# A causal attention stage with PSUM banks of their own for its first and last projections, and a short routing program merged into the stage behind it

## The chip, the core and the metric

One core of a Trainium2 chip runs the whole program. The metric is the device time of one execution in microseconds (us), the median of three runs. PE is the matrix engine (TensorE), PEld its weight loads, DVE the vector engine, ACT the scalar engine, POOL the general engine (GpSimd), SP the engine that issues most transfers. PSUM is the accumulator memory of PE, in banks of 512 float32 per partition.

## The reference, cut to what matters

```
x = L0_attn_x                                          # (8, 1024, 256) float32
x = layernorm(x + attn(x))                             # 16 heads of 16, causal
x = layernorm(x + ffn(x))                              # local and routed attention

def attn(x):
    xn = layernorm(x) * ln_g + ln_b
    q, k, v = split(xn @ w_qkv.T + b_qkv)
    probs = softmax(causal(q @ k.T) * scale / 0.1) * clip(sigmoid(xn @ w_ent.T + b_ent), 0.1, 2)
    return ((probs @ v) @ w_out.T + b_out) * 0.1

def ffn(x):
    light = window_attention(rmsnorm(x))               # windows of 128 tokens, 8 heads of 64
    for (token, num) in ((q_token, 256), (kv_token, 512)):
        s = x @ token                                  # (8, 1024) scores of a route
        a, b = 0, -s
        for _ in range(50):                            # coordinate descent
            a = log(num * 9/8) - logsumexp(s + b); b = -relu(s + a)
        scores = exp(s + a + b); sel, idx = top_k(scores, num)
    heavy = attention(x[idx_q], x[idx_kv])             # over the routed tokens
    return light + scatter(heavy, idx_q)
```

## The kernel before

**Three stages, two programs between.** `causal_attention` computes the first layer and writes its normed rows to DRAM (`x1_scratch`). `descent_start` is a short program (block) of its own that prepares the descent's first bounds and issues the loads of the next stage. `feed_forward` holds the local (window) stage, in whose iterations the descent and the top-k search run, and the routed stage. A block ends only when all its engines have reached its end, SP's queue of transfer issues among them.

**The causal stage** works in units of 8 heads of one sample: 16 units, two (`hg` 0 and 1) for each of 8 samples `b`. Every engine runs the same list of steps, (b, hg) = (-1,0), (-1,1), (0,0), ... (7,1), (8,0), each of 96 beats. In a step three units overlap: `main` (transposed scores psT, exponentials on ACT, values psO), `ahead` (the scores psS of the next unit, of which DVE takes row maxima) and `proj` (the projections of the unit after that). The order in a step is written by hand in slot lists: `XT_SLOT` (four transposes of the normed rows, "xt"), `PJ_SLOT` (four projections, "pj": halves of q and k), `V_SLOT`, `AT_SLOT` (transposes of the attention's output, "at"), `Y_SLOT` (four output projections, "y"), `OT_SLOT`. All of these tasks share one PSUM bank, `psM`: PE's `misc` first waits for the evacuation of the task before (`task_before`). The first step has nothing but xt and pj, the last (8,0) nothing but the end of the last unit, at and y (the fill and the tail of the stage).

A projection is split into three bfloat16 parts: ACT writes the high part (L505), DVE the rest (L691), ACT the middle part (L512), POOL the low part (L446). When all four are done SP writes `qp` and `kp` to `part_scratch` in DRAM (L321, L322; beat `PARTS_OUT`), and when these have landed it reads them back in the layout of heads, 12 transfers for heads 0 to 3 (`stacks(0)`, L336 and L338) and 12 for heads 4 to 7 (`stacks(1)`), each of 128 KB. The scores (L832) of a unit wait for its first 12.

In the fill DVE computes the moments of sample 0 and normalizes its rows (L569, 8 instructions), while POOL sets three rows of `ks` to one (L413, 2 memsets). In a step with y, the DVE work of a pair of tiles goes by a `stage` that is a distance in beats behind its `Y_SLOT`: 2 sum with the residual (L706), 3 moments (L711), 5 aggregates (L716), 7 the norm (L726), behind POOL's inverse root (L452, L454); POOL then multiplies the rows with both routing tokens (L462), ACT sums the products (L528), and stage 13 copies the sums into `scol` (L722). Where two stages fall on one beat, the loop's tuple gives the order:

```
for stage in (13, 7, 5, 3, 2):
    if not f["epi"] or n - stage not in Y_SLOT:
        continue
```

**Between the stages** `descent_start` makes constants on POOL (L955 to L969), transposes `scol`, and takes the maximum over each sample on DVE and PE in three round trips, while SP issues 7 loads of local weights and two of rows (L887 to L897) and then 10 of the routed stage (L1092 to L1103).

**The local stage** begins with the scaling of the weights by gamma on DVE (L1597, L1598; PE waits for it at its first instruction), the squares on ACT (L1475), a root on POOL (L1430), the row scales on DVE (L1602 to L1615), and PE's pieces: two transposes (L1902), evacuated by ACT and DVE (L1480, L1620), then Q0 to Q3, K0 to K3, V0 to V3 (L1912). 64 iterations follow.

Of the kernel before, what the change touches and what calls it, by code (L numbers as in the profile page):

```python
# [7 lines left out]
P = 128  # L8
# [46 lines left out]
def causal_attention(nc, x, ln_g, ln_b, w_qkvT, b_qkv, w_ent, b_ent, w_outT, b_out, toks_in, stat_dram, part_dram, x1_dram, scol):  # L55

    with ExitStack() as ctx:
# [10 lines left out]
        ident = sb("ident", [P, P])  # L68
# [49 lines left out]
        orec = sb("orec", [P, 4, 4])  # L118

# [3 lines left out]
        psM = pb("psM", [P, 512])  # L123
        mT = psM[0:PARTS * 4 * NT, 0:P // 2].bitcast(BF16)
# [55 lines left out]
        s_dot = sem("s_dot")  # L180
        s_out = sem("s_out")
# [19 lines left out]
        PARTS_OUT = {0: 45, 1: 33}  # L201
# [85 lines left out]
        def _(sp):  # L287
# [23 lines left out]
            def step(b, hg, mid):  # L311
# [3 lines left out]
                def parts_out():  # L315

                    need(sp, pj_lo, 4 * (u + 2) + 4)
                    need(sp, pj_mid, 4 * (u + 2) + 4)
                    for half in range(2):
                        need(sp, stk[1 - hg][half], 192 * ((b + 1) if hg == 0 else (b + 2)))  # L320
                    sp.dma_start(part_dram[0].rearrange("c p t -> p c t"), qp[:]).then_inc(pt_out, 16)  # L321
                    sp.dma_start(part_dram[1].rearrange("c p t -> p c t"), kp[:]).then_inc(pt_out, 16)  # L322

                def stacks(half):

                    if half == 0:
                        need(sp, pt_out, 32 * (u + 3))
                        if mid or u >= 0:
                            need(sp, sc, BEATS * (u + 1))
# [27 lines left out]
                for n in range(BEATS):  # L357
                    if f["main"] and n == M1_SLOT + 1:
                        maxima(u, 1)
                    if f["proj"] and n == PARTS_OUT[hg]:  # L360
                        parts_out()
# [9 lines left out]
                if f["proj"]:  # L371
                    stacks(1)
# [5 lines left out]
        def _(pool):  # L378
# [26 lines left out]
            def step(b, hg, mid):  # L405
                f = flags(b, hg, mid)
                u = 2 * b + hg
                for n in range(BEATS):
                    if not mid and (b, hg, n) == (-1, 0, 0):
                        need(pool, rstd_ready, 1)  # L410
# [44 lines left out]
                    if f["epi"] and n - 9 in Y_SLOT:  # L455
# [4 lines left out]
                        need(pool, s_dot, 2 * ROUTES * i)  # L460
                        for route in range(ROUTES):
# [6 lines left out]
        def _(act):  # L468
            act.wait_ge(w_first, 16 * FIRST)

            def step(b, hg, mid):
                f = flags(b, hg, mid)
                u = 2 * b + hg
                for n in range(BEATS):
# [16 lines left out]
                    if f["pre"] and n - 1 in XT_SLOT:  # L491
# [4 lines left out]
                        act.activation(xnT[:, kt, 512 * half:512 * half + 512], psM[:], ACT.Identity,  # L496
                                       bias=bcol[:, kt:kt + 1], scale=gcol[:, kt:kt + 1]).then_inc(xt_out, 1)
                    if f["proj"] and n - 2 in PJ_SLOT[hg]:
# [4 lines left out]
                        if k == 0:  # L503
                            need(act, pt_out, 32 * (u + 2))
# [422 lines left out]
def descent_start(nc, scol, d, load_next):  # L927

    with ExitStack() as ctx:
        def sb(name, shape, dt=F32):  # L930
            return ctx.enter_context(nc.sbuf_tensor(name, shape, dt))
# [1249 lines left out]
```

## Time and profile before

| | |
|---|---|
| runs | 2644.53, 2644.81, 2646.18 us; median 2644.81 |
| the profiled execution's own time | 2644.79 us |
| its span, first to last instruction | 2643.1 us (1.7 us lie outside) |
| mean granted clock of PE | 0.964 |
| busy over the span | PE 89%, DVE 69%, ACT 56%, POOL 24% |
| causal stage | 0 to 1419.3 us; its fill up to the first scores at 74.9, its tail from about 1385 |
| `descent_start` | 1419.6 to 1439 us |
| local and routed stages | from 1439 us |

The busy shares are averages over stages with different limits. Where PE is busy nearly all the time, work on other engines hardly counts; where it stands idle, the wait that ends last sets the time.

### The profile page before, as it was taken

Reading aid. Unit: us, or ns where it says so; the run is one execution under the profiler, and the core shown is the slowest. Engines: PE = TensorE matmul, PEld = TensorE weight load, DVE = VectorE, ACT = ScalarE, POOL = GpSimd, SP = SyncE. Lnnn points to the kernel's source line nnn. Section 1 sums busy time; section 2 is a strip of 40 time slices with the busy share of each in tenths; the row PEclk is TensorE's granted clock in tenths of the full one; section 3 lists DMA queues with packets and bytes.
Section 4 is the critical chain, followed back from the end, with each engine's and each line's share of the span. In section 5 each row is a group of like instructions: output and inputs, shape, how many; then the busy total and the mean of one; then the engine's idle time right before and its main releaser. Section 6 shows DMA issues by size and latency. Waiting matters only on the chain. (4 is left out here: it accounts for less than half of the span.)

```text
span 2643.1 us, 42660 instructions
## 1 busy us (share of the span) xinstructions
PE 2345.7 (89%) x14763; PEld 1288.4 (49%) x14763; DVE 1825.4 (69%) x5268; ACT 1469.7 (56%) x3287; POOL 643.9 (24%) x563
## 2 busy tenths in 40 slices
PE   2789999999999999999983999999999969999992
PEld 0334445444454444445432566666666644554451
DVE  3777788787887878877812567676667844566674
ACT  1066666666766666666672466665664224555551
POOL 3100121211203112120212122222222143445413
PEclk9799999999999999999995999999999989999996
DMA  3734353444453453443304000000000012234313
GB/s 91 104 66 73 63 90 66 101 78 87 79 77 80 70 103 68 66 86 54 54 21 119 17 9 17 9 17 9 17 9 9 1 62 75 68 83 102 81 41 84
DMA packets 125718, 159.18 MB, mean 60 GB/s; under 512 B 22658, under 2 KB 83501, under 8 KB 125408
## 3 DMA queue, kind: packets, MB, share of 16 engines
q1 hardware_dynamic: 116288, 141.66, 26.7%
q0 software_dynamic: 9216, 14.78, 2.8%
q8 instruction: 120, 1.97, 0.3%
q14 instruction: 94, 0.77, 0.1%
HBM read 105.18 MB, written 61.74 MB: 63 GB/s over the span
## 5 line engine op out<-in xcount | busy, mean ns | idle before, releaser
L536 ACT ACTIVATE pf<-psT 128x512 f32<-128x512 f32 (+3 forms) x1536 | 671.8, 495 | 373.9 <-PE psT L844 267.9
L626 DVE CUSTOM_DVE_ANT_0 psS<-psS,mask_qk 128x128 f32<-128x128 f32 (+3 forms) x1024 | 495.1, 498 | 206.0 <-PE psS L832 204.7
L832 PE MATMUL psS<-ks,qs 96*128 96x512 bf16 (+3 forms) x1536 | 506.5, 335 | 53.6 <-DMA ks<-part_scratch 24.2
L841 PE MATMUL psT<-qs,ks 99*128 99x512 bf16 (+3 forms) x1536 | 491.5, 329 | 18.0 <-ACT pf L536 14.2
L629 DVE TENSOR_REDUCE m<-psS 128x1 f32<-128x512 f32 x512 | 350.0, 684 | 54.7 <-PE psS L832 53.3
L832 PEld LDWEIGHTS psS<-ks,qs 96*128 96x128 bf16 x1536 | 150.9, 98 | 283.1 <-issue 77.9
L815 PE MATMUL psO<-pf,vx 128*32 128x512 f32 (+3 forms) x3072 | 288.8, 494 | 0.0
L1439 POOL TENSOR_TENSOR l_pn<-l_pr,l_rs 128x1024 f32<-128x1024 f32 x64 | 121.3, 1896 | 549.2 <-DVE l_rs L1636 549.1
L844 PE MATMUL psT<-mask_kq,ident_b 128*128 128x128 bf16 x1024 | 223.6, 220 | 0.0
L841 PEld LDWEIGHTS psT<-qs,ks 99*128 99x128 bf16 x1536 | 150.4, 98 | 137.3 <-ACT pf L536 89.9
L1407 POOL DMA_INDIRECT chosen_scratch<-h_xb,rowT x128 | 127.8, 999 | 121.4 <-DVE h_xb L1797 77.5
L1813 DVE TENSOR_REDUCE h_nm<-h_psS 128x1 f32<-128x512 f32 x128 | 82.3, 684 | 99.5 <-PE h_psS L2056 99.5
L790 PE MATMUL psM<-xnT,wqk 128*128 128x512 f32 x256 | 137.8, 623 | 9.1 <-DVE rest L691 5.4
L815 PEld LDWEIGHTS psO<-pf,vx 128*32 128x32 f32 x3072 | 80.1, 109 | 132.8 <-issue 76.7
L626 DVE DVE_READ_ACCUMULATOR2_ANT m<- 128x1 f32 x1024 | 143.6, 140 | 0.0
L844 PEld LDWEIGHTS psT<-mask_kq,ident_b 128*128 128x128 bf16 x1024 | 101.0, 99 | 68.2 <-issue 1.3
L1499 ACT ACTIVATE l_pT<-l_psP 128x512 f32<-128x512 f32 x128 | 69.5, 595 | 114.9 <-PE l_psP L1948 113.7
L1988 PE MATMUL l_psYZ<-l_wo,l_aT 128*128 128x256 f32 x512 | 126.1, 390 | 4.6 <-DVE l_aT L1754 4.2
L1624 DVE TENSOR_REDUCE l_nmax<-l_psS 128x8 f32<-128x1024 f32 x64 | 78.3, 1223 | 65.7 <-PE l_psS L1924 65.7
L1912 PE MATMUL l_psX<-l_xhT,l_wkv 128*128 128x512 f32 x256 | 123.0, 605 | 0.0
L1912 PE MATMUL l_psX<-l_xhT,l_wq 128*128 128x512 f32 x256 | 121.9, 611 | 0.9 <-DVE l_xhT L1620 0.9
L1988 PEld LDWEIGHTS l_psYZ<-l_wo,l_aT 128*128 128x128 f32 x512 | 97.9, 194 | 49.8 <-issue 21.5
(253 smaller groups left out, 4087.2 us busy)
## 6 DMA issues: line engine op xcount, KB each, us to landing
qs<-part_scratch SPq DMA_DIRECT2D x192, 128.0 KB, 6.8
ks<-part_scratch SPq DMA_DIRECT2D x192, 128.0 KB, 7.3
part_scratch<-qp SPq DMA_DIRECT2D x16, 768.0 KB, 3.6
part_scratch<-kp SPq DMA_DIRECT2D x16, 768.0 KB, 5.2
xin<-in_L_attn_x_dram SPq DMA_DIRECT2D x8, 1024.0 KB, 12.9
xres<-in_L_attn_x_dram SPq DMA_DIRECT2D x8, 1024.0 KB, 15.6
x_scratch<-xn SPq DMA_DIRECT2D x32, 256.0 KB, 2.1
l_xu<-x_scratch SPq DMA_DIRECT2D x16, 512.0 KB, 3.9
```

Of the source, the lines that this page charges most:

```text
L536: act.activation(pf[:, m % RING, h, 0:w], psT[:, n % 3, 0:w], ACT.Exp, scale=SCALE).then_inc(ex, 1)
L626: v.tensor_tensor_reduce(out=psS[:, n % 3, 0:w], in0=psS[:, n % 3, 0:w], in1=mask_qk[:, 512 - w:512], scale=1.0, scalar=-3e38, op0=ALU.add ...
L629: v.tensor_reduce(m2[:, i, j, c:c + 1], psS[:, n % 3, 0:w], AX.X, ALU.max).then_inc(mx, 1)
L790: last = pe.matmul(psM[:], wqk[:, part, col:col + P], xnT[:, part, 512 * half:512 * half + 512], start=part == 0, stop=part == 1)
L815: last = pe.matmul(psO[VP * h:VP * h + VP, a - 512 * c:512], vx[g][:, j, 4 * qd + h, :], pf[:, pm % RING, h, 0:w], start=j == 0, stop=j == ...
L832: pe.matmul(psS[:, n % 3, 0:w], qs[g1][0:QK_ROWS, i, P * j:P * j + P], ks[g1][0:QK_ROWS, i, a:a + w], start=True, stop=True).then_inc(sc, 1)
L841: last = pe.matmul(psT[:, n % 3, 0:w], ks[hg][:, i, P * j:P * j + P], qs[hg][:, i, a:a + w], start=True, stop=not diag)
L844: last = pe.matmul(psT[:, n % 3, 0:P], ident_b[:], mask_kq[:], start=False, stop=True)
L1407: pool.indirect_dma_start(out=chosen[b][:, :], out_offset=bass.IndirectOffsetOnAxis(ap=rowT[:, at:at + 1], axis=0), in_=xb[b % 2][:, c, :] ...
L1439: pool.tensor_tensor(pn[:], l_pr[:], l_rs[:, 1, :].unsqueeze(2).to_broadcast([P, FH, P]), ALU.mult).then_inc(s_n, 1)
L1912: last = pe.matmul(out, lhs, rhs, start=kt == 0, stop=kt == KT - 1)
L1988: last = pe.matmul(psY, l_aT[:, ft, :], lw_o[:, ft, :], start=ft == 0, stop=ft == FT - 1)
```

## The change

1. Banks: `fill_bank` and `tail_bank` give the four xt and the four pj of the first step, and the four at and the four y of the last, one bank each (`psS`, `psT`, `psO` are idle there). PE no longer waits for the task before.
2. `qp` and `kp` go out in two halves of 512 columns, in every step, at an earlier and at the old beat. In the first step `stacks(1)` waits until the first 12 transfers have landed.
3. POOL's memsets of `ks` move from the start of the first step to its beat 46, behind the last low part.
4. ACT runs one small activation as soon as its inputs are there.
5. The order of DVE's stages on one beat changes in all steps with y; in the last step POOL and ACT do the products and sums of one route, DVE those of the other (the new stage 9).
6. `descent_start` is gone. Its instructions stand in the local stage, between the pieces; `ident` is taken over from the causal stage. The loads are issued in the local block: the four of w_q and w_kv by ACT, the rest by SP, the second rows ahead of w_o. The scaling by gamma comes behind the first row scales (`folded`).

```
+        def fill_bank(kind, k):
+            if kind == "xt":
+                return (psS[:, 0, :], psS[:, 1, :], psS[:, 2, :], psO[:])[k]
+            return (psT[:, 0, :], psT[:, 1, :], psT[:, 2, :], psM[:])[k]
+        def tail_bank(kind, k):
+            if kind == "at":
+                return (psS[:, 0, :], psS[:, 1, :], psS[:, 2, :], psT[:, 0, :])[k]
+            return (psT[:, 1, :], psT[:, 2, :], psO[:], psS[:, 0, :])[k]
+        def own_bank(kind, b, hg):
+            if (b, hg) == (-1, 0):
+                return kind in ("xt", "pj")
+            return b == B and kind in ("at", "y")
+        def bank_of(kind, b, hg, k):
+            if not own_bank(kind, b, hg):
+                return psM[:]
+            return fill_bank(kind, k) if b < 0 else tail_bank(kind, k)
...
-        PARTS_OUT = {0: 45, 1: 33}
+        PARTS_OUT = {0: (35, 45), 1: (22, 33)}
...
+                def parts_out(half):
+                    need(sp, pj_lo, 4 * (u + 2) + 2 * half + 2)
+                    need(sp, pj_mid, 4 * (u + 2) + 2 * half + 2)
...
+                    cols = slice(512 * half, 512 * half + 512)
+                    sp.dma_start(part_dram[0].rearrange("c p t -> p c t")[:, :, cols], qp[:, :, cols]).then_inc(pt_out, 16)
+                    sp.dma_start(part_dram[1].rearrange("c p t -> p c t")[:, :, cols], kp[:, :, cols]).then_inc(pt_out, 16)
...
                 if f["proj"]:
+                    if not mid and (b, hg) == (-1, 0):
+                        need(sp, stk[0][0], 192)
                     stacks(1)
...
-                    if not mid and (b, hg, n) == (-1, 0, 0):
-                        need(pool, rstd_ready, 1)
+                    if not mid and (b, hg, n) == (-1, 0, 46):
+                        need(pool, pj_lo, 4)
                         for g in range(2):
                             need(pool, k_ones, g)
                             pool.memset(ks[g][QK_ROWS:QK_ROWS + PARTS, :, :], 1.0).then_inc(k_ones, 1)
...
-                        for route in range(ROUTES):
+                        for route in range(ROUTES if b < B else 1):
                             pool.tensor_tensor(prod[:, route, :, :], ...
...
             act.wait_ge(w_first, 16 * FIRST)
+            act.activation(warm[:], bcol[:, 0:1], ACT.Identity)
...
-                    for stage in (13, 7, 5, 3, 2):
+                    for stage in (13, 5, 3, 2, 7, 9):
...
+                        elif stage == 9:
+                            if b == B:
+                                need(v, y_done, 2 * e + 2)
+                                for tt in (2 * k, 2 * k + 1):
+                                    v.tensor_tensor_reduce(out=prod[:, 1, tt % 2, :], in0=xn[:, tt, :], in1=toks[:, 1, :], scale=1.0,
+                                                           scalar=0.0, op0=ALU.mult, op1=ALU.add,
+                                                           accum_out=sr[:, 1, tt:tt + 1]).then_inc(s_last, 1)
...
-                    if part == 0:
+                    to = bank_of(kind, b, hg, k)
+                    if part == 0 and not own_bank(kind, b, hg):
                         prev = task_before(b, hg, mid, n)
...
+    def load_weights(self, act, wq, wkv):
+        for kt in range(KT):
+            rows = slice(P * kt, P * kt + P)
+            act.dma_start(self.w_q[:, kt, :], wq[rows, :]).then_inc(self.w_in, 16)
+            act.dma_start(self.w_kv[:, kt, :], wkv[rows, :]).then_inc(self.w_in, 16)
...
-def descent_start(nc, scol, d, load_next):
...
         @block.sync
         def _(sp):
+            load_next(sp)
             local_loads(sp)
...
+            load_weights(act)
             squares(0)
...
+            first_bounds()
             scales(0)
             scaled_rows(0)
+            folded()
+            row_bounds()
             empty(0, PIECES[:2])
             scales(1)
             scaled_rows(1)
-            empty(0, PIECES[2:10])
+            empty(0, PIECES[2:6])
+            bounds_out()
+            empty(0, PIECES[6:10])
...
-            pieces(0, PIECES[:10])
+            pe.transpose(psYZ[:, 0:P], scol[:].rearrange("p r t -> p (r t)"), d.ident[:]).then_inc(i_ps, 1)
+            pieces(0, PIECES[:2])
+            pe.wait_ge(i_v, 2)
+            pe.transpose(psYZ[0:1, P:2 * P], cmax, d.ident[:]).then_inc(i_ps, 1)
+            pe.wait_ge(l_made_v, 2 * KT)
+            pieces(0, PIECES[2:6])
+            pe.wait_ge(made_c, 11)
+            pe.wait_ge(i_v, 4)
+            pe.matmul(psZ, bmax, one, start=True, stop=True).then_inc(i_ps, 1)
+            pieces(0, PIECES[6:10])
```

`first_bounds` is a copy and a maximum on DVE, `row_bounds` a maximum over 128 and a copy on one partition, `bounds_out` a copy of one column; `folded` is the old scaling of the weights, behind the same wait for all seven loads of `w_in`, w_o among them.

## Rows read from the trace of the kernel before

**Rows 1.** The page: span, and busy tenths of PE in 40 equal slices.
```profile
span 2643.1 us, 42660 instructions
...
PE   2789999999999999999983999999999969999992
```

**Rows 2.** Timeline from 0: start us, us, engine, line, operation, idle before and releaser.
```profile
12.11 16.04 DVE L569 TENSOR_SCALAR xn<-xin,mv,rstd 128x256 f32<-128x256 f32 x8 [2.06 <-POOL rstd L401]
12.13 13.93 POOL L413 MEMSET ks<- 3x8192 bf16 x2
...
27.00 1.09 PE L767 MATMUL psM<-ident,xn 128*128 128x128 f32 x4 [27.00 <-DVE xn L569]
...
36.30 3.75 PE L790 MATMUL psM<-xnT,wqk 128*128 128x512 f32 x4 [0.92 <-ACT xnT L496]
...
50.74 0.69 ACT L505 ACTIVATE kp<-psM,bqk 128x512 bf16<-128x512 f32 x1 [1.41 <-PE psM L790]
...
52.24 0.63 ACT L512 ACTIVATE kp<-rest 128x512 bf16<-128x512 f32 x1 [0.82 <-DVE rest L691]
...
54.12 0.38 SPq L321 DMA_DIRECT2D part_scratch<-qp  x1
...
59.76 0.33 SPq L336 DMA_DIRECT2D qs<-part_scratch  x1
```

**Rows 3.** Timeline from 48 us: the first scores of the kernel.
```profile
74.88 2.16 PE L832 MATMUL psS<-ks,qs 96*128 96x128 bf16 x6 [24.18 <-DMA ks<-part_scratch]
```

**Rows 4.** One line, L569: duration ns min/median/max, first and last start.
```profile
L569 DVE TENSOR_SCALAR xn<-xin,mv,rstd x8: 395/402/7093, 12.1 to 27.7; 128x256 f32<-128x256 f32 x8
```

**Rows 5.** One line, L338, 657 to 663 us: six of twelve transfers issued alone.
```profile
L338 SPq DMA_DIRECT2D ks<-part_scratch x6: 425/426/608, 657.8 to 662.7; - x6
...
DMA to landing us min/median/max: 3.9/6.9/9.9
```

**Rows 6.** Timeline, 686 to 692 us: a step with y in the middle.
```profile
686.06 0.73 DVE L726 TENSOR_SCALAR xn<-xn,mv,rstd 128x256 f32<-128x256 f32 x2
...
686.71 0.69 DVE L706 SCALAR_TENSOR_TENSOR xn<-psM,xres 128x512 f32<-128x512 f32 x1
...
689.47 0.42 ACT L528 ACTIVATE junk<-prod 128x256 bf16<-128x256 f32 x1 [1.82 <-POOL prod L462]
...
691.60 0.28 PE L841 MATMUL psT<-qs,ks 99*128 99x256 bf16 x1 [0.97 <-ACT pf L536]
```

**Rows 7.** Groups of instructions, 1385 to 1419.5 us: count, busy us, mean ns, idle before.
```profile
L462 POOL TENSOR_TENSOR prod<-xn,toks 128x512 f32<-128x512 f32 x8 | 10.1, 1278 | 3.6 <-ACT junk L528 1.9 <-DVE xn L726 1.7
...
L767 PE MATMUL psM<-ident,AO 128*128 128x128 f32 x16 | 3.9, 390 | 3.0 <-ACT AOT L518 2.1 <-DVE AO L616 0.9
...
L711 DVE BATCH_NORM_STATS2 stats<-xn 128x6 f32<-128x256 f32 x8 | 3.0, 418 | 0.1
...
L726 DVE TENSOR_SCALAR xn<-xn,mv,rstd 128x256 f32<-128x256 f32 x8 | 2.9, 409 | 6.1 <-POOL rstd L454 6.1
```

**Rows 8.** Timeline, 1385 to 1450 us: tail, block between, start of the local stage.
```profile
1393.97 3.75 PE L797 MATMUL psM<-wo,AOT 128*128 128x256 f32 x8 [0.78 <-ACT AOT L518]
...
1419.03 0.24 DVE L722 COPY scol<-sr 128x8 f32<-128x8 f32 x2 [4.43 <-ACT junk L528]
...
1419.57 0.36 SPq L887 DMA_DIRECT2D l_xu<-x_scratch  x1
...
1439.11 0.65 DVE L1597 TENSOR_SCALAR l_wq<-l_wq,l_gamma 128x512 f32<-128x512 f32 x1 [14.54 <-PEq L929]
...
1441.45 0.17 DVE L1702 MEMSET r_zero<- 128x128 f32 x1
...
1445.18 1.94 PE L1902 MATMUL l_psX<-r_ident,l_xh 128*128 128x128 f32 x8 [20.81 <-DVE l_xh L1615]
...
1448.00 2.90 PE L1912 MATMUL l_psX<-l_xhT,l_wq 128*128 128x512 f32 x3 [0.87 <-DVE l_xhT L1620]
```

**Rows 9.** One line, L897: the load of w_o in the block between, issued at 1423.0.
```profile
DMA to landing us min/median/max: 7.2/7.2/7.2
```

More of the change, by code:

```diff
@@ L503, in step @@
                         if k == 0:
-                            need(act, pt_out, 32 * (u + 2))
-                        act.activation((kp if isk else qp)[:, 0, 512 * half:512 * half + 512], psM[:], ACT.Identity,
+                            need(act, pt_out, 64 * (u + 2))
+                        act.activation((kp if isk else qp)[:, 0, 512 * half:512 * half + 512], bank_of("pj", b, hg, k), ACT.Identity,
                                        bias=bqk[:, 2 * isk + hg:2 * isk + hg + 1]).then_inc(pj_hi, 1)
@@ L517, in step @@
                         need(act, at_ps, 4 * (b - 1) + k + 1)
-                        act.activation(AOT[:, kt, 512 * half:512 * half + 512], psM[:], ACT.Copy).then_inc(at_out, 1)
+                        act.activation(AOT[:, kt, 512 * half:512 * half + 512], bank_of("at", b, hg, k), ACT.Copy).then_inc(at_out, 1)
                     if f["epi"] and n - 11 in Y_SLOT:
@@ L522, in step @@
                         e = 4 * (b - 1) + k
-                        need(act, s_prod, ROUTES * (e + 1))
+                        need(act, s_prod, ROUTES * (e + 1) if b < B else ROUTES * 4 * (B - 1) + k + 1)
                         if k == 0:
                             need(act, s_out, ROUTES * (b - 1))
-                        for route in range(ROUTES):
+                        for route in range(ROUTES if b < B else 1):
                             for c in range(2):
@@ L766, in misc @@
                         for t in range(4):
-                            last = pe.transpose(psM[:, P * t:P * t + P], src[:, 4 * half + t, P * kt:P * kt + P], ident[:])
+                            last = pe.transpose(to[:, P * t:P * t + P], src[:, 4 * half + t, P * kt:P * kt + P], ident[:])
                     elif kind == "ot":
@@ L789, in misc @@
                         col = H * isk + P * hg
-                        last = pe.matmul(psM[:], wqk[:, part, col:col + P], xnT[:, part, 512 * half:512 * half + 512],
+                        last = pe.matmul(to, wqk[:, part, col:col + P], xnT[:, part, 512 * half:512 * half + 512],
                                          start=part == 0, stop=part == 1)
@@ L796, in misc @@
                         for kt in range(KT):
-                            last = pe.matmul(psM[:, H * part:H * part + H], AOT[:, kt, tok:tok + P], wo[:, kt, :],
+                            last = pe.matmul(to[:, H * part:H * part + H], AOT[:, kt, tok:tok + P], wo[:, kt, :],
                                              start=kt == 0, stop=kt == KT - 1)
@@ L1103, in load_first, with feed_forward @@
         sp.dma_start(self.w_o[:], wo.rearrange("(f p) n -> p f n", p=P)).then_inc(self.w_in, 16)
-def feed_forward(nc, x1_dram, local, inputs, heavy, acc, rcol, d, rowT, backT, deltaT, chosen, routed_rows, out):
+def feed_forward(nc, x1_dram, local, inputs, heavy, load_weights, load_next, acc, scol, rcol, d, rowT, backT, deltaT, chosen, routed_rows, out):
     with ExitStack() as ctx:
```

168 lines of the change are left out of this document (74 added, 94 removed).

## The prediction, as put on record before the result was known

> **What bounds the kernel now.** I read the page first. Its row of PE's busy tenths [rows 1] shows a machine that is bound by PE nearly throughout, with three holes: the first two slices (66 us each), and slices 21 and 22 around 1400 us. The change works in these holes, so I left the chain of waits and went to the timelines there, then to single lines and groups for prices.
>
> In the fill, the first scores start at 74.88 us, after a wait of 24 us for a transfer [rows 3]. The reader is to see a chain with one link at a time [rows 2]: DVE normalizes from 12.11 for 16.04 us; PE's first transposes start at 27.00, the projections at 36.30, SP writes the parts at 54.12 and reads them back from 59.76. The first link is odd: 8 instructions with a median of 0.402 us, one of which took 7.093 [rows 4], beside two POOL memsets of 13.93 us together [rows 2]. 16.04 less 6 or 7 x 0.4 leaves the length of the two memsets: DVE stood still while POOL wrote.
>
> In the second hole the copy of the sums at 1419.03 ends the causal stage. From 1419.57 the short block runs, and DVE's first local instruction comes at 1439.11 after 14.54 us in which nothing but the block's end was awaited [rows 8]: its small computation was over by 1424.6 (1439.11 less 14.54), so SP's loads held the block open. PE's first projections start at 1448.00.
>
> The measured time of 2644.79 us of the profiled execution is its span of 2643.1 [rows 1] and 1.7 outside; the median of the runs is 2644.81, so the sum can be made against either.
>
> **The fill.** Without the memsets ahead of it, DVE's eight take 8 x 0.40 = 3.2 us, from 12.11 to 15.3 [rows 2, 4]. The first four transposes need only four tiles and run at 13.7 to 14.8; the other three groups need all eight. In banks of their own they follow each other at 1.09 us a group [rows 2], 15.3 to 18.6, and with the 0.92 us that PE waits for the last evacuation [rows 2] the projections start at 19.5, not at 36.30. ACT's first table load falls into the time in which DVE normalizes and costs nothing; without that cover it would stand in this chain, as now.
>
> The first projection took 3.75 us at 36.30 [rows 2]: four instructions at 0.94, which I read as PE at its lower clock level (1.2 of 2.4 GHz; half of it would do at the upper). In the changed kernel PE has worked from 13.7 on with small gaps. I take 3.0 us, to 22.5; bounds 1.9 and 3.75. Then ACT sets the pace: high part, DVE's rest, middle part take 2.13 us (50.74 to 52.24 + 0.63), and the 1.41 us for which ACT waited on PE before each high part [rows 2] goes three times, since PE has the next projection ready in another bank. The fourth high part starts at 22.5 + 3 x 2.13 = 28.9; from there to SP's write it is 54.12 - 50.74 = 3.38 us [rows 2]: 32.3, against 54.12. If PE stayed at the low level for all four, they would end at 34 and the write comes at 37.
>
> The write then has only the second half to move. Both parts whole took 59.76 - 54.12 = 5.64 us [rows 2]; half the bytes cost between half of it and all of it, 2.8 to 5.64. I take 3.8, since a part of it is latency: reads start at 36.1. From there to the first scores it was 74.88 - 59.76 = 15.1 us [rows 2, 3], with 24 transfers in the queue. The change holds the second 12 back, but 12 issued alone, the last at 662.7 after a first K at 657.8, landed 9.9 us later, 14.8 after it [rows 5]: the queue is served in order, and the wait gives the first 12 nothing. Scores start at 51.2: **23.5 us** gained (bounds 17 to 25). Behind the new wait SP has only the second 12 and the parts of step (-1,1); the second 12 land about 17 us later, before beat 48.
>
> The memsets now run from about 32.3 to 46.2, where DVE waits for the read-back: covered, with 5 us in hand. Without that cover DVE's maxima would stand still for what sticks out.
>
> **The steps in the middle.** Four transfers of parts for two cost SP two issues per step. The read-back is issued at the half of the step, and what is issued at 662.7 has landed by 672.6 [rows 5] while this step still runs at 691.6 [rows 6]: 19 us of cover; nothing.
>
> The order of the stages does cost. On three of four pairs DVE now sums the next pair (0.69 us) before the norm of this one [rows 6]: the norm, and with it POOL's product and ACT's sums, come 686.71 - 686.06 = 0.65 us later. ACT's queue is in order: it already waits 1.82 us for the product, and PE 0.97 us for the exponential queued behind [rows 6]. So a part of 7 x 3 x 0.65 = 13.7 us lands on PE. The first pairs have slack in the ring of three PSUM banks; PE in turn gets psM earlier by the same 0.65. Bounds: a gain of 2, a loss of 13.7; I take **2.5 us lost**, between, nearer to the gain since only one wait in four reaches PE in these rows.
>
> **The tail.** The four at lose their waits for the evacuation, 2.1 us [rows 7]: the first y starts at 1391.9 instead of 1393.97 [rows 8] and ends at 1395.6, still at the lower clock. Then POOL's products (2 x 1.28 us a pair [rows 7]) no longer set the pace, as half of them is gone; DVE does: sum 0.69, moments 2 x 0.42, norm 0.73 [rows 6, 7], aggregates some 0.35 (estimate), and the two products with sums of the other route, which no row shows. Bounds for these: the two moments over the same tile, 0.84, and POOL's pair, 2.56; I take 1.0, by the engine that it runs on. That is 3.6 a pair. Three pairs and the first 1.9 of the fourth are 12.7, and a wait for the second y of about 1.8: 1410.1. The last root, norm, product and two sums (1.1 + 0.7 + 1.3 + 1.0) and the copies give 1414.5 against 1419.27: 4.8. I take **4.5 us** (bounds 0.5, with products at 2.56, to 6).
>
> A lock would take from this. The Trainium skill (SBUF — State Buffer, Who interferes with whom) says that a DVE instruction with two SBUF inputs and a POOL instruction that reads SBUF exclude each other. The new stage 9 and POOL's product are such a pair; rows 4 show a lock, but for another pair of instructions. By that rule the last product would wait for stage 9, 1.0 us, and the tail gains 3.5, not 4.5.
>
> **The block between.** The local block now opens 0.3 us after the copies, as the short one did [rows 8]. Call it T; it was 1419.57, and Q0 came at T + 28.4 [rows 8]. Now nothing waits for the routed loads. Two paths meet at `folded`: the rows, squares, root, scales and transposes, 6.1 us from 1439.1 to 1445.18 [rows 8] behind a landing of rows at about T + 4; and the seven weight loads. w_o was issued at 1423.0 and landed 7.2 later [rows 9], T + 10.6, with everything before it; now the second rows (half a MB) are ahead of it as well, at most 1.2 us more: T + 11.8. The weights come last. Then folded 2.34 us (1439.11 to 1441.45), which stood off the path before, the row bounds 0.6 and the evacuation of the second transpose 0.75 (estimates, by DVE rows of such sizes): Q0 at T + 15.5. Gain 12.9; PE's three small instructions in between cost 0.5. **12.4 us** (bounds 10 to 14).
>
> ACT's four issues, some 2 us, lie before the rows land. The Trainium skill (DMA: Bandwidth & Descriptors, Issuing engines are not separate DMA queues) says that a second issuing engine saves only the time of issuing. By it the landing stays at T + 11.8; if ACT's transfers came in addition, the rows would be last, Q0 at T + 14, and the total 1.5 us better.
>
> **Sum.** 23.5 - 2.5 + 4.5 + 12.4 = 37.9 us; I round down to 37.5, for PE is cold a little longer after the earlier transposes: 2644.8 - 37.5 = 2607.3. Everything behind 51 us, and behind Q0, repeats the same work at PE's pace, so shifts are kept.
>
> **Rivals.**
> - *More is lost in the middle or to the clock.* All 21 products delay PE in full (11.2 us more than taken), or PE stays at its lower level through the fill (4.5 more): 2612 to 2619. For it speaks PE's wait in rows 6, against it the earlier psM.
> - *More is gained.* The first 12 reads land sooner with no others behind them, up to 6 us, or the order costs nothing: 2599 to 2603. Rows 5 speak against the first.
> - *The banks do nothing.* In the fill ACT's and DVE's chain keeps the old pace of 3.5 us, in the tail DVE's queue does: of the fill 11.8 us by the memsets, 1.3 of the table load (36.30 - 27.00 is 9.3, of which four rounds of 1.09 + 0.92 are 8.0) and 1.8 of the halves remain, with 12.4 and -2.5: 2620. Against it: ACT's wait for PE was the psM of the projection before.
> - *Slower.* The later products in the middle steps: a product that comes too late stops ACT, its exponentials, PE's T and with it the next maxima. To eat up 40 us, each of 21 would have to cost PE 1.9 us, three times its own delay, and 2.1 to end slower by 0.2%. Rows 6 show a stall of 0.97 for a wait of 1.82, so stalls are not multiplied but damped.
>
> **How the numbers follow.** Forecast 2607.3, its own range 2603 to 2612: 0.6. More lost 0.18, more gained 0.13, the banks do nothing 0.05, slower 0.02, no change 0.02. The range of 8 in 10 takes the more-gained cases to 2599 and the more-lost cases to 2618. 0.2% is 5.3 us, about what a measurement of this kernel tells from no change; all cases but the last two are faster by more.
>
> **What would show it.** In the changed trace: L569 about 3.2 us long in all; projections from 19 to 20; four high parts 2.1 apart; first scores at 50 to 52; memsets over before them. In a middle step the norm behind the sum, and ACT's wait for the product near 2.4 us. The copy into `scol` 27 to 29 us earlier than 1419; from there to Q0 some 16 us, with DVE waiting for w_o. The prediction is wrong if the memsets still stop DVE, if the loads issued by ACT land much later than T + 12, or if middle steps grow by more than 2 us each.

## The result, and the profile after

The changed kernel takes 2598.86 us (median of four runs, 2598.14 to 2599.88) against 2645.49 (2644.53 to 2646.75) beside it: a ratio of 0.9824, 95% interval 0.9807 to 0.9841, so 46.6 us faster. The forecast was 37.5 us less, 2607.3, in a range of 2599 to 2618 us. The span of the profiled executions fell from 2643.1 to 2598.2 us, by 44.9; why that is less than the 46.6 is taken up below.

**The fill.** The timeline of the changed kernel from 12 us, over all engines (start, duration, engine, line; in brackets the idle time before, and what ended it):

```profile
12.09 2.67 DVE L597 TENSOR_SCALAR xn<-xin,mv,rstd 128x256 f32<-128x256 f32 x8 [2.06 <-POOL rstd L428]
13.62 3.17 PE L806 MATMUL psS<-ident,xn 128*128 128x128 f32 x12 [13.62 <-DVE xn L597]
16.58 1.06 PE L806 MATMUL psO<-ident,xn 128*128 128x128 f32 x4
18.51 7.40 PE L829 MATMUL psT<-xnT,wqk 128*128 128x512 f32 x12 [0.87 <-ACT xnT L524]
22.33 0.69 ACT L533 ACTIVATE qp<-psT,bqk 128x512 bf16<-128x512 f32 x1 [3.87 <-PE psT L829]
...
28.42 0.67 ACT L533 ACTIVATE kp<-psM,bqk 128x512 bf16<-128x512 f32 x1
...
31.79 0.36 SPq L346 DMA_DIRECT2D part_scratch<-qp  x1
31.82 13.90 POOL L440 MEMSET ks<- 3x8192 bf16 x2
...
35.62 0.33 SPq L361 DMA_DIRECT2D qs<-part_scratch  x1
```

Against [rows 2]: DVE's eight take 2.67 us for 16.04; the projections start at 18.51 for 36.30; ACT's four high parts stand (28.42 - 22.33) / 3 = 2.03 us apart, without a wait for TensorE; the memsets run beside SP's transfers. The first scores start at 50.61 instead of 74.88 [rows 3].

**The tail.** TensorE's timeline after the change:

```profile
1363.36 1.53 PE L806 MATMUL psS<-ident,AO 128*128 128x128 f32 x12 [0.81 <-DVE AO L644]
1364.73 0.60 PE L806 MATMUL psT<-ident,AO 128*128 128x128 f32 x4
1366.17 3.72 PE L836 MATMUL psT<-wo,AOT 128*128 128x256 f32 x16 [0.84 <-ACT AOT L546]
1369.73 1.89 PE L836 MATMUL psO<-wo,AOT 128*128 128x256 f32 x8
1371.46 1.89 PE L836 MATMUL psS<-wo,AOT 128*128 128x256 f32 x8
```

The sixteen transposes run on without the gaps of [rows 7], and the first y takes half of the 3.72 us of the third row, not the 3.75 of [rows 8]. The windows (start and end; length; busy time and count of PE, PEld, DVE, ACT and POOL; granted clock as a share of 2.4 GHz; DMA share; GB/s) say why. First the kernel before, then the changed one:

```profile
1387.00:1390.00 3.00, 1.69 (x8) 1.08 (x8) 0.07 (x1) 0.96 (x2) 0.00 (x0) 0.77 0.01 3
1390.00:1402.00 12.00, 9.47 (x24) 6.48 (x24) 2.42 (x8) 1.42 (x3) 1.46 (x3) 0.50 0.00 1
```

```profile
1363.00:1366.00 3.00, 1.97 (x16) 1.73 (x16) 0.31 (x1) 1.95 (x4) 0.00 (x0) 1.00 0.01 3
1366.00:1374.00 8.00, 7.17 (x32) 6.00 (x32) 5.23 (x18) 0.91 (x5) 2.20 (x3) 1.00 0.11 35
```

Before, TensorE went down to 1.2 GHz (granted clock 0.77, then 0.50) among the interrupted transposes; now it stays at 2.4 (1.00). The copy into `scol`, from DVE's timeline with three of the new products (L757) ahead of it:

```profile
1372.38 1.08 DVE L757 CUSTOM_DVE_ANT_0 prod<-xn,toks 128x256 f32<-128x256 f32 x1
...
1373.39 0.41 DVE L757 CUSTOM_DVE_ANT_0 prod<-xn,toks 128x256 f32<-128x256 f32 x1
...
1384.52 1.47 DVE L757 CUSTOM_DVE_ANT_0 prod<-xn,toks 128x256 f32<-128x256 f32 x1
...
1386.74 0.24 DVE L751 COPY scol<-sr 128x8 f32<-128x8 f32 x2 [0.74 <-ACT junk L556]
```

**The block between**, from the timeline of all engines:

```profile
1387.27 0.40 ACTq L932 DMA_DIRECT2D l_wq<-in_L_ffn_wq_light_dram  x1
...
1389.43 0.93 SPq L941 DMA_DIRECT2D l_wo<-in_L_ffn_wo_light_dram  x1
...
1399.06 0.48 DVE L1584 TENSOR_SCALAR l_wq<-l_wq,l_gamma 128x512 f32<-128x512 f32 x1 [1.13 <-DMA l_wo<-in_L_ffn_wo_light_dram]
...
1402.45 10.03 PE L1929 MATMUL l_psX<-l_xhT,l_wq 128*128 128x512 f32 x16 [2.28 <-DVE l_xhT L1624]
```

w_o has landed 11.8 us and Q0 starts 15.2 us after the block opens (1387.27). The forecast was 11.8 and 15.5; before the change Q0 came after 28.4 [rows 8].

**The account by stage.** The stages end at the first scores, at the last copy of `oT`, at the copy into `scol`, at the first `l_psP` and at the last row of `h_y`; all are read from timelines, in us. The last column is a second profile of the changed kernel (after_again, below).

| stage | before | after | gained | forecast | gained, second profile |
|---|---|---|---|---|---|
| fill | 74.88 | 50.61 | 24.3 | 23.5 | 26.2 |
| middle | 1310.07 | 1310.57 | -0.5 | -2.5 | -0.7 |
| tail | 34.08 | 25.56 | 8.5 | 4.5 | 8.6 |
| block between | 55.89 | 43.34 | 12.5 | 12.4 | 12.4 |
| rest | 1159.37 | 1159.30 | 0.1 | 0 | 0.3 |
| sum | | | 44.9 | 37.9 | 46.8 |

Fill and block came as forecast, and the tail gained nearly twice its term. The middle lost a fifth of its term by this table, but half a microsecond is within its scatter: in the 13 profiles with these same middle steps it takes 1308.1 to 1311.2 us. A steadier measure follows with m_order.

### The profile page after: what moved, and what is told of

Read it like the earlier page. It is cut to its first block and busy times, and to the rows that moved or that the text cites. A ratio compares the mean times of both kernels' runs of the same rounds, so it can differ in the third digit from the quotient of the medians.

```text
span 2598.2 us, 42692 instructions
## 1 busy us (share of the span) xinstructions
PE 2338.1 (90%) x14763; PEld 1284.6 (49%) x14763; DVE 1818.2 (70%) x5284; ACT 1464.9 (56%) x3272; POOL 637.5 (25%) x557
## 5 line engine op out<-in xcount | busy, mean ns | idle before, releaser
L829 PE MATMUL psM<-xnT,wqk 128*128 128x512 f32 x244 | 129.9, 614 | 3.5 <-DVE mt L626 2.8
```

The costliest lines, as they stand in the source:

```text
L829: last = pe.matmul(to, wqk[:, part, col:col + P], xnT[:, part, 512 * half:512 * half + 512], start=part == 0, stop=part == 1)
```

## The experiments

The theory, from the rows above: the tail's surplus comes from TensorE's level, that is, which of the two clocks it is granted (A); the banks keep it at the upper one by closing the gaps. Its rival (B): the split of the products between POOL and DVE gave the tail its gain. Stages are compared by the profiles, one for each kernel, since the medians of one kernel differ by up to 2 us from one set of runs to another (2643.84 to 2646.07 for the kernel before). Every kernel is the changed one with the edit shown. In the tail what counts is the stretch from the last copy of `oT` to the copy into `scol`, 25.56 us after the change.

**t_psm, t_psm_busy, t_pool_both.**

```diff
 t_psm, t_psm_busy
-            return b == B and kind in ("at", "y")
+            return False
 t_psm_busy, behind each at and y of the tail
+                        pe.matmul(psS[:, 0, :], wqk[:, 0, 0:P], xnT[:, 0, 0:512], start=True, stop=True)
 t_pool_both
-                        for route in range(ROUTES if b < B else 1):
+                        for route in range(ROUTES):
```

> The tail's transposes and outputs go back to the one bank psM; the split of the products stays. Theory A (the tail gained 8.5 us instead of 4.5 because its transposes ran without gaps and TensorE kept its upper level): the clock falls again among the transposes, the first y takes 3.75 us again and starts some 4 us later, each y waits for the sum before it, and the copy of the sums comes 7 to 9 us later than in the changed kernel: a total of 2606 to 2608 us. Theory B (the products, half of them off POOL, gave the tail its gain): the copy comes at most 2 us later, some 2600 us.

> The same with one bank, but behind each transpose group and each y of the tail TensorE runs one idle product of 128 x 512 into a free bank (its result is read by nobody). The waits for the evacuation stay, the gaps are filled. Theory A: the clock stays at its upper level, the first y takes 1.9 us, and the copy of the sums comes 3 to 4.5 us later than in the changed kernel instead of 7 to 9, though TensorE has more to do. Theory B, or a theory in which only the waits for the one bank cost: as late as with one bank and gaps, or later.

> Banks of the tail kept, but the products of both routes on POOL and their sums on ACT as before the change, no product with sum on DVE. Theory A: POOL's pace of 4.3 to 4.4 us a pair replaces DVE's 4.11, and the last pair has two products and four sums behind its norm: the copy of the sums 2 to 3.5 us later, some 2601 to 2602 us. Theory B: the tail loses most of what it gained, 6 us or more, 2605 us.

t_psm took 2606.33 us, its stretch 31.92: 6.4 later, short of the 7 to 9. t_psm_busy took 2602.92, stretch 28.72: 3.2 later. t_pool_both took 2601.86, stretch 28.10: 2.5 later. TensorE's timeline of t_psm, then of t_psm_busy (L843 is the idle product, whose result nobody reads):

```profile
1364.30 1.11 PE L806 MATMUL psM<-ident,AO 128*128 128x128 f32 x4 [0.69 <-ACT AOT L546]
...
1369.79 3.75 PE L836 MATMUL psM<-wo,AOT 128*128 128x256 f32 x8 [0.78 <-ACT AOT L546]
1374.33 1.99 PE L836 MATMUL psM<-wo,AOT 128*128 128x256 f32 x8 [0.78 <-DVE xn L734]
```

```profile
1362.70 0.65 PE L806 MATMUL psM<-ident,AO 128*128 128x128 f32 x4
1363.18 1.02 PE L843 MATMUL psS<-xnT,wqk 128*128 128x512 f32 x2
...
1366.81 1.97 PE L836 MATMUL psM<-wo,AOT 128*128 128x256 f32 x8
```

This is the telling pair: more work for TensorE, the same single bank, and the tail is 3.2 us shorter, because transposes (0.65 for 1.11) and first y (1.97 for 3.75) run at the upper level. So of the banks' 6.4 us at least half is the level; the other half is left for the waits for one bank and for what the idle products themselves cost, which no run separates. The split is worth 2.5 us with the banks and, together with the new order of the stages, 34.08 - 31.92 = 2.2 without. B falls as the main cause of the 8.5.

**m_order.**

```diff
-                    for stage in (13, 5, 3, 2, 7, 9):
+                    for stage in ((13, 7, 5, 3, 2) if b < B else (13, 5, 3, 2, 7, 9)):
```

> In the middle steps the norm stands again ahead of the next pair's sum; the tail keeps the new order. From first scores to the last copy of oT the changed kernel is 0.5 us longer than the one before. If the order alone costs this, the stretch comes back by 0.5 us (total 2598.3). If the forecast's 2.5 us was right and something else in the middle steps gave 2 us back, it comes back by 2 to 3 us (2596). If the earlier release of psM is worth more than the later norm, it gets longer.

2599.09 us: by its time m_order can't be told from the changed kernel. The profile tells more. Two copies into `scol`, one round of two steps apart, first of the changed kernel, then of m_order:

```profile
511.04 0.25 DVE L751 COPY scol<-sr 128x8 f32<-128x8 f32 x2 [0.41 <-ACT junk L556]
...
671.70 0.25 DVE L751 COPY scol<-sr 128x8 f32<-128x8 f32 x2 [0.41 <-ACT junk L556]
```

```profile
509.02 0.24 DVE L751 COPY scol<-sr 128x8 f32<-128x8 f32 x2 [0.42 <-ACT junk L556]
...
669.55 0.24 DVE L751 COPY scol<-sr 128x8 f32<-128x8 f32 x2 [0.41 <-ACT junk L556]
```

A round takes 160.66 us against 160.53, and 160.52 in the kernel before. These rounds are steady: with the new order they take 160.62 to 160.72 us in all profiles, with the old one 160.49 to 160.56. So the order costs 0.13 us a round, some 0.9 in seven rounds, and nothing else of the change costs these rounds anything.

**f_psm, f_memset, f_whole, f_nowait.**

```diff
 f_psm
-                return kind in ("xt", "pj")
+                return False
 f_memset
-                    if not mid and (b, hg, n) == (-1, 0, 46):
-                        need(pool, pj_lo, 4)
+                    if not mid and (b, hg, n) == (-1, 0, 0):
+                        need(pool, rstd_ready, 1)
 f_whole
-        PARTS_OUT = {0: (35, 45), 1: (22, 33)}
+        PARTS_OUT = {0: (45,), 1: (33,)}
 f_nowait
-                        need(sp, stk[0][0], 192)
-            act.activation(warm[:], bcol[:, 0:1], ACT.Identity)
```

> In the fill the transposes and projections go back to the one bank psM, all else of the change stays. By the terms of the forecast: three waits of 0.92 us for evacuations and three of 1.41 us of ACT for TensorE come back, 7 us, and if the gaps also take TensorE to its lower level, some 2 us more: first scores 6 to 9 us later, total 2605 to 2608 us. Rival: the chain of ACT, DVE and POOL sets the pace in any case, at most 3 us.

> The two memsets go back to their place ahead of the first transposes. If DVE stands still while POOL writes, the normalization takes 16 us again instead of 2.67 and the first scores come 13.4 us later, total 2612 us. Rival: a part of the 13.4 us was the rest of the fill, then less.

> Each step's parts are written whole again, in two transfers after the second half. The forecast priced the split at 1.8 us in the fill and nothing in the middle steps: first scores 1.8 us later, total 2600.7 us. Rival: the transfer of the half that is left costs as much as the whole (fixed latency), then no difference.

> Without the new wait of SP between the first and the second twelve reads, and without the small early activation of ACT. Theory: the queue is served in order, so the first twelve land when they did, 15.0 us after the first issue, and the table load stands at the program's start in any case: first scores within 0.3 us. Rival: the second twelve slow the first, up to 6 us later; without the activation the table load comes into the chain, 1.3 us.

The first scores come at 57.95 us (time 2606.37), 61.87 (2610.95), 52.34 (2599.23) and 49.30 (2598.73). The first scores of f_psm, then DVE's norms and the first scores of f_memset:

```profile
57.95 2.16 PE L871 MATMUL psS<-ks,qs 96*128 96x128 bf16 x6 [22.12 <-DMA ks<-part_scratch]
```

```profile
12.02 16.04 DVE L597 TENSOR_SCALAR xn<-xin,mv,rstd 128x256 f32<-128x256 f32 x8 [2.06 <-POOL rstd L428]
...
61.87 2.16 PE L871 MATMUL psS<-ks,qs 96*128 96x128 bf16 x6 [22.94 <-DMA ks<-part_scratch]
```

Each has to be set beside a profile in which the first projection ran at the same level. With the slow one, as in the first profile (50.61), f_psm is 7.3 us later and f_whole 1.7; with the quick one, as in the second (48.67), f_memset is 13.2 and f_nowait 0.6 later. So the memsets were worth 13.2, the banks 7.3 and the halves 1.7, near the forecast's terms. f_nowait takes out two things at once. Of its 0.6 us, 0.4 is there when its projections start: its table load (1.28 us) now stands ahead of ACT's first evacuation. That leaves 0.2 for the wait behind the first twelve reads. Only the total times of f_psm and f_memset can be told from the changed kernel's.

**b_sp, b_fold.**

```diff
 b_sp
-            load_weights(act)
 ...
         self.load_x(sp, x1_dram, 0, 0)
+        load_weights(sp)
 b_fold
-                v.wait_ge(lw_in, 16 * 7)
+                v.wait_ge(lw_in, 16 * 4)
 ...
             folded()
-            row_bounds()
             empty(0, PIECES[:2])
+            row_bounds()
+            folded_kv()
```

> SP issues the local block's four weight transfers itself again, behind the first rows; ACT issues none. Forecast's view (an order of bytes through shared engines, the weights land last in any case): w_o lands later only by the time of four more issues on one queue, about 2 us; Q0 comes 0 to 2 us later, total 2599 to 2601 us. Rival (ACT's queue moves its bytes beside SP's and the second queue was a good part of the 12.5 us): Q0 4 us later or more, 2603 us.

> The query weights, their two columns of gamma, the key and value weights and w_o have semaphores of their own; DVE scales the query weights, evacuates the second transpose, and scales the key and value weights behind it, before K. If the wait for w_o (1.13 us) and the scalings that Q0 doesn't need stand in the path of Q0, it comes 1.5 to 2 us earlier, total 2597 us. Rival: the query weights land as late as w_o, then only the scalings go, 0.5 to 1 us.

From the copy into `scol` to Q0 it is 15.7 us in the changed kernel (15.8 in the second profile). In b_sp it is 15.25, at a total of 2599.27 us. Its timeline, from the opening of the block:

```profile
1386.44 0.36 SPq L926 DMA_DIRECT2D l_xu<-x_scratch  x1
...
1390.54 0.51 SPq L942 DMA_DIRECT2D l_wo<-in_L_ffn_wo_light_dram  x1
...
1397.76 0.49 DVE L1584 TENSOR_SCALAR l_wq<-l_wq,l_gamma 128x512 f32<-128x512 f32 x1 [1.60 <-DMA l_wo<-in_L_ffn_wo_light_dram]
```

Both views were wrong in sign: Q0 came earlier, not later. SP issues w_o 1.9 us later behind the opening than in the changed kernel (4.1 for 2.2), but it lands after 7.2 us instead of 9.6, that is 11.3 us after the opening instead of 11.8, and DVE still waits for it. That is the 0.5 us. The first rows, too, land 4.1 us after their issue instead of 5.1. So ACT as a second issuer gained nothing here. The Trainium skill (DMA: Bandwidth & Descriptors, Issuing engines are not separate DMA queues) says that transfers started by several engines at once save only the time that it takes to issue them. The trace agrees: the later issue by SP alone did not make the last landing later. What is left for the block's 12.4 us is the merged block and the loads that it no longer waits for; no run separates these two.

In b_fold Q0 comes after 13.76 us, 2.0 earlier, as its theory had it, but its time is 2598.4 us, which can't be told from the changed kernel's 2598.86. In its profile the stretch behind the block is 2.0 us longer: 730 us later, where the routed stage opens, TensorE's first products ran at the lower level, as the two rows show (b_fold, then the changed kernel).

```profile
2130.66 3.75 PE L2070 MATMUL h_psF<-h_xq,h_wq 128*128 128x256 f32 x8 [0.78 <-ACT h_xq L1516]
```

```profile
2136.18 1.97 PE L2059 MATMUL h_psF<-h_xq,h_wq 128*128 128x256 f32 x8 [0.78 <-ACT h_xq L1512]
```

This is not b_fold's alone. In all 20 profiles, the kernel before among them, these products took 1.97 us where Q0 to Q3 had taken 10.0 or more (7 profiles), and 3.65 to 3.75 where Q0 to Q3 had taken 9.9 or less (13 profiles). What ties the two together stays open, but a gain at Q0 may come back there as a loss of 1.8.

**w_busy and best, then w_fill, w_between, fold_order and best2.** best and best2 are w_busy and the two small ones together, each with b_fold's and m_order's edits; fold_order has those two edits alone.

```diff
 ahead of the first transposes (w_busy 15, w_fill 10)
+            for _ in range(10):
+                pe.matmul(psT[:, 0, :].rearrange("p (a c) -> p a c", a=4), ident[:],
+                          ident[:].unsqueeze(1).to_broadcast([P, 4, P]), start=True, stop=True)
 behind the first projections (w_busy 50, w_fill 25)
+                            pe.matmul(psO[:], wqk[:, 0, 0:P], xnT[:, 0, 0:512], start=True, stop=True)
 in the local block behind the first and second small transposes (w_busy 16 and 4, w_between 7 and 1)
+                pe.matmul(psP[:, 0:4, :], d.ident[:], d.ident[:].unsqueeze(1).to_broadcast([P, 4, P]), start=True, stop=True)
```

> TensorE runs idle products (results read by nobody) where it waits: 15 ahead of the first transposes, 50 between the first projections and the first scores, 16 and 4 in the local block ahead of Q0. If its lower level costs time in these three places, the first transposes and projections take half as long, the first ten us of scores shrink by 2 us, and Q0 to Q3 take 7 us instead of 8.8 to 10: total 5 to 7 us less than the changed kernel, 2592 to 2594 us. Rival: DVE and ACT set the pace there, then at most 2 us, 2597 us or more; if the idle products run past the transfers they wait beside, it gets slower.

> The idle products, the separate semaphores with the query weights first, and the norm ahead of the next sum in the middle steps, together. The three lie in different stages, so their gains add up: what the idle products give (5 to 7 us), 1.5 to 2 us of the local block, 0.9 us of the middle steps: 2589 to 2592 us. With TensorE at its upper level the earlier Q0 could meet K's weights too early, then 1 us less.

2623.83 and 2622.63 us: 25 and 24 us slower than the changed kernel. The number of products was my error. A product of 512 columns of f32 makes two records of 0.43 us; I had counted one. In w_busy the 50 ran on to 71 us, past the transfers they wait beside, and the 16 and 4 held Q0 back to 21.0 us behind the copy. What they were to show for the block is in the trace all the same: Q0 to Q3 took 7.03 us instead of 10.03.

> Idle products in the fill alone, now sized by the trace of the kernel with too many (one takes 0.86 us at the upper level, twice what I had counted): 10 ahead of the first transposes, 25 between the projections and the first scores. If the lower level costs time here, transposes and the first projection end 1 to 3 us earlier and the first ten us of scores shrink by about 2 us: total 2594 to 2597 us, and the executions scatter less. If the chain of ACT and DVE hides it: within 1 us of the changed kernel.

> Idle products ahead of Q0 alone, 7 and 1. In the kernel with too many, the sixteen records of Q0 to Q3 took 7.03 us instead of 8.6 to 10.0, so K comes 2 to 3 us earlier behind Q0: total 2596 to 2597 us. If Q0 is held by the weights and DVE, its start does not move.

> The separate semaphores with the query weights first, and the norm ahead of the next sum in the middle steps, without idle products. By their single runs (2 us earlier Q0; 0.13 us in each of seven rounds of two steps): 2.9 us less than the changed kernel in the profile, total 2596 to 2597 us. If only the clock's phase made them look faster, no difference.

> All four: idle products in both places in the smaller numbers, separate semaphores, old order in the middle steps. If the lower level is what is left in these holes, the gains add up to 6 to 8 us: 2591 to 2593 us. If idle products delay the first work behind them, or ACT and DVE set the pace, 2595 us.

w_fill took 2598.81 us, no gain. Its first scores come at 48.33, as where the first projection happens to be quick, and the stretch behind them is as long as ever (13.0 us to the first projection that waits for DVE, 13.1 in the changed kernel), with waits for DVE's maxima in it. fold_order took 2597.27, 1.6 and 0.7 us under the two medians of the changed kernel (2598.86 and 2597.97), where 2.9 were expected. w_between took 2597.41, with Q0 to Q3 at 10.12 us; best2 took 2593.53, with Q0 to Q3 at 7.11. The idle product behind the second small transpose, and Q0 to Q3, from w_between, then from best2_again, the second profile of best2:

```profile
1394.40 1.91 PE L1960 MATMUL l_psP<-ident 128*128 128x512 f32 x2
1398.03 10.12 PE L1929 MATMUL l_psX<-l_xhT,l_wq 128*128 128x512 f32 x16 [1.72 <-DVE l_xhT L1624]
```

```profile
1394.41 1.02 PE L1975 MATMUL l_psP<-ident 128*128 128x512 f32 x2
1396.11 7.11 PE L1944 MATMUL l_psX<-l_xhT,l_wq 128*128 128x512 f32 x16 [0.68 <-ACT l_xhT L1475]
```

In w_between the level was gone before the wait of 1.72 us ahead of Q0: the idle product ahead of that wait already took 1.91 us instead of 1.02, and the granted clock reads 0.50 from 1393.9 on. In best2 it held through waits of 1.8 and 0.6 us.

**after_again, best2_again:** the changed kernel and best2, unchanged, side by side.

> The changed kernel once more, unchanged, for a second profile and more times. If TensorE's level at the first projection and at Q0 differs between executions, this profile may show 5.4 us for the first three projections instead of 7.4, or 8.6 to 8.8 us for Q0 to Q3 instead of 10.0, and its span then lies 1 to 3 us under 2598.2. If the profile's span was right and the timed runs of before were late, it shows 7.4 and 10.0 again.

> The combined version beside the changed kernel on one chip. If its gain of 5.3 us between different calls is real, it is 4 to 6 us under the changed kernel here as well; if it came from the chip, under 2 us.

after_again: 2597.97 us (ratio 0.9824, 0.981 to 0.9838), span 2596.2; best2_again: 2593.07 (0.9804, 0.9791 to 0.9818), 4.9 us less. In the profiles it is 5.75 us less up to the last `h_y`: 2.3 in the middle steps (0.9 by the rounds, the rest within the scatter), 5.45 in the block (Q0 2.5 earlier, Q0 to Q3 3.0 shorter), and 1.9 given back behind the block, where the routed stage opens with 3.75 us for 1.97. In after_again the first three projections took 5.42 us, not 7.40, from TensorE's timeline:

```profile
18.38 5.42 PE L829 MATMUL psT<-xnT,wqk 128*128 128x512 f32 x12 [0.87 <-ACT xnT L524]
```

That is 2.0 us of the span, which in this profile is 46.9 us shorter than before. It bears on the gap between 44.9 and 46.6: the first profile fell on the slowest of the four runs of the changed kernel, 1.0 us above its median, and on one of the kernel before that lay 0.7 under its own. That the level made the 1.0 is likely, but only profiled executions show it. Of the 13 profiles with the new fill and no idle products there, eight show 5.42 and five 7.1 to 7.9.

## Why the prediction was off, step by step

- *The fill* (23.5, with 17 to 25): right in mechanism and in parts. DVE 2.67 for the forecast 3.2, projections at 18.51 for 19.5, the write at 31.79 for 32.3, reads at 35.62 for 36.1, first scores at 50.61 for 51.2. The hit at 50.61 owes a part to luck: projections start 1.0 us earlier than forecast, and the first takes 0.8 longer. For it I had taken 3.0 us, between 1.9 and 3.75; executions show both ends, and the quicker one, the more frequent in these profiles, carries the gain past my upper bound (26.2).
- *The memsets covered; the order of the queue; the halves:* right. The memsets end at 45.72, five us ahead of the first scores; the wait gives the first twelve reads 0.2 us; the halves gave 1.7 us for 1.8.
- *The middle* (2.5 lost): the mechanism is there, the size too large. In the list of waits POOL's and ACT's waits grew as forecast; here from 176 to 1306 us after the change, and under it the same stretch of the kernel before, 200 to 1330 us (engine, line awaited: total us, times, longest us; PEld are TensorE's weight loads):

```profile
POOL prod L489 <- DVE xn L764: 40.3, 28, 2.4
ACT junk L556 <- POOL prod L489: 36.1, 28, 2.1
PEld psT L880 <- ACT pf L564: 68.9, 157, 1.5
```

```profile
POOL prod L462 <- DVE xn L726: 32.2, 28, 1.7
ACT junk L528 <- POOL prod L462: 30.4, 28, 1.8
PEld psT L841 <- ACT pf L536: 62.1, 150, 1.3
PEld psM L797 <- DVE xn L706: 6.0, 7, 0.9
```

  ACT waits 5.7 us longer for the products and the weight loads 6.8 longer for exponentials, but their 6.0 us of waiting for the sum to free psM have no row after the change (the list goes down to 0.7). I had named that return and not priced it. By the rounds the net loss is 0.9.
- *The tail* (4.5, bounds 0.5 to 6; measured 8.5): **this step failed.** "The first y starts at 1391.9 ... and ends at 1395.6, still at the lower clock": I took the transposes' and y's durations from rows at the lower level and removed only the waits between them, though it was in those gaps that the level had fallen: with them the first y takes 3.75 us (t_psm), with them filled 1.97 (t_psm_busy), and without them half of 3.72. Set on the times of the kernel before (23.77 us added, the shift at the last copy of `oT`), y started at 1389.9 and its sum at 1392.0, 3.6 us ahead of 1395.6. That is nearly all of the 3.7 by which the tail's 8.5 exceeds the unrounded 4.8. Behind it two errors cancel by luck (18.8 us to the end of the copies, 18.9 forecast): DVE takes 4.11 us a pair for 3.6, and the wait of 1.8 for a second y didn't come.
- *The lock:* half right. I had POOL's last product wait 1.0 us for stage 9. It was DVE that waited: L757 takes 0.41 us alone, 1.47 beside POOL's last product and 1.07 to 1.08 beside each of the three before. POOL's last product takes 1.50 us instead of 1.29, so only 0.2 fell on the path to the copy, for which DVE waits on ACT's sums behind that product. The dearer part I had not looked for: the lock adds some 0.7 us to DVE's pace in each of the first three pairs, where I had 1.0 us for both products. The Trainium skill (SBUF — State Buffer, Who interferes with whom) says that a DVE instruction with two SBUF inputs contends with a POOL instruction that reads SBUF. The trace agrees that they do, with the sizes just given.
- *The block between* (12.4): right, at 12.5 and 12.4, down to the landing of w_o. The 1.2 us that I added for the second rows has no row of its own; the landing at 11.8, as forecast, bears out the sum that it stands in. Of the loads on ACT I said that they would not help; by the profile of b_sp they cost 0.5 us up to Q0.
- *The sum:* 4.0 from the tail, 2.0 from the middle, 0.8 from the fill, and the 0.4 rounded away make up most of 44.9 - 37.5 = 7.4. The 1.7 more of the medians is the choice of the profiled executions, of which the first projection's level is the likely part. Of the rivals "more is gained" (2599 to 2603) came closest, but for the greater part by another way than it named: the first scores came no sooner behind the first read (15.0 us for 15.1), and only the order's price, 0.9 for 2.5, is its doing.

## What to carry to other kernels

Where a change closes the gaps between TensorE's instructions, don't take their price from the rows with gaps without asking at which level those rows ran; in this tail that step was worth 3.6 us. A stage's hole has a price beyond its length: the first products behind it may run at half rate, in some executions and not in others, so a gain of 2 us read from one profile has to be checked against a second one. And a wait that a delay lengthens on one engine may be paid for by one that it shortens on another; both are in the list of waits and both need a price.

## What the runs showed of the hardware

- TensorE at 1.2 GHz cost the tail 3.2 us or more: eight idle products put into it made it that much shorter (t_psm against t_psm_busy).
- In the fill the profile's column reads a granted clock of 1.00 in both profiles of the changed kernel, while four transposes take 1.06 us (0.60 in the tail) and the first projection 2.0 or 3.8: there the durations, not the column, tell the rate.
- Idle products don't hold the level for certain. With waits of 1.9 us (w_between) and 1.8 (best2) ahead of the transposes, w_between lost it about there (granted clock 0.50 from 1393.9, the transposes from 1393.09) and best2 did not. What decides between them stays open.
- The level behind one hole goes with that behind another: where Q0 to Q3 took 10.0 us or more, the routed stage's first products 730 us later took 1.97, else 3.65 to 3.75, in all 20 profiles.
- A DVE product of two SBUF inputs (L757) takes 0.41 us alone and 1.07 to 1.47 beside POOL's product.
